# A graph attention layer: the one-hot of nodes by edges compared on VectorE instead of transposed on TensorE

## The edit

`hotT` is no longer made from `hot` by TensorE and ScalarE. SyncE loads the window's `dst` into all 128 partitions, and VectorE compares it with each partition's node number. `sel`, one column of `hotT`, is copied by ScalarE. The gathers of the first two windows no longer wait for the table: they fetch only the x half of the rows from x itself during the head, and the head computes their h half with eight more steps of transpose, projection and addition. SyncE's loop is written out in full. Some pieces are put in another order for the last window, and PE gets a wait there.

```diff
+        dst_all = [sb(f"dst_all{k}", [P, W], I32) for k in range(2)]
+    EARLY_STEPS = [(w, c) for w in range(2) for c in range(NC)]
+    HEAD_STEPS = len(STEPS) + len(EARLY_STEPS)
...
+            def load_dst_all(b):
+                sp.dma_start(dst_all[b.two][:, :], dst[bass.ds(edge_at(b), W)].rearrange("(a w) -> a w", a=1)
+                             .to_broadcast([P, W])).then_inc(dst_all_in[b.two], 16)
...
@@ gpsimd
+            for b in (at_block(0, n) for n in range(2)):
+                pool.wait_ge(index_in[b.four], 32)
+                for c, tiles in enumerate(CHUNKS):
+                    for g in tiles:
+                        pool.indirect_dma_start(got[b.four][:, g, D:2 * D], None, x,
+                                                bass.IndirectOffsetOnAxis(ap=src_i[b.four][:, g:g + 1], axis=0))\
+                            .then_inc(gathered[b.four][c], 16)
...
-                if not exists(b):
+                if not exists(b) or not follows(b, 2):
                     return
@@ scalar, step
+                    copy_sel(b)
                     tanh(b, 0)
                     tanh(b, 1)
                 if exists(nxt):
                     split_h(nxt, 0)
-                    copy_hot(nxt, 0)
...
                     split_h(nxt, 1)
-                    copy_hot(nxt, 1)
@@ tensor
+            def transpose_early(s):
+                w, c = EARLY_STEPS[s - len(STEPS)]
+                pe.wait_ge(gathered[w][c], 16 * len(CHUNKS[c]))
+                pe.wait_ge(xT_sb, s - 1)
+                for k, g in enumerate(CHUNKS[c]):
+                    last = pe.transpose(ps_hd[s % 2][0:D, k * P:(k + 1) * P], got[w][:, g, D:2 * D], ident[:, :])
+                last.then_inc(xT_ps, 1)
...
-                if exists(nxt):
-                    transpose_hot(nxt, 0)
-                    transpose_hot(nxt, 1)
@@ vector
+            def place_nodes(b):
+                dve.wait_ge(dst_all_in[b.two], (b.twos + 1) * 16)
+                if follows(b, 1):
+                    dve.wait_ge(hotT_built[NP - 1], b.n)
+                column = node_all[:, b.n:b.n + 1] if b.known else node_all[:, bass.ds(b.n, 1)]
+                chain("node", dve.tensor_copy(node[:, :], column), b)
+
+            def build_hotT(b, p):
+                a, z = piece(p)
...
+                dve.tensor_scalar(hotT[b.two][:, a:z, :],
+                                  dst_all[b.two][:, :].rearrange("p (e g) -> p g e", g=TILES)[:, a:z, :],
+                                  node[:, 0:1], None, ALU.is_equal).then_inc(hotT_built[p], 1)
@@ vector, step
                 if exists(third):
                     finish_nodes(third)
+                if exists(nxt):
+                    place_nodes(nxt)
+                    build_hotT(nxt, 0)
                 if exists(b):
                     add(b, 2)
                     dot(b, 1)
-                if exists(before):
+                if exists(before) and not final(before):
                     dve.wait_ge(xw_in[before.four], (before.fours + 1) * 16)
                     neighbours(before, xw[before.four][:, :])
                 if exists(nxt):
                     split_h(nxt, 1)
+                    build_hotT(nxt, 1)
                 if exists(b):
                     add(b, 3)
                     dot(b, 2)
```

More of the change, by code:

```diff
@@ L162, in gnn_layer @@
         raw = [sb(f"raw{k}", [P, TILES]) for k in range(2)]
+        dst_all = [sb(f"dst_all{k}", [P, W], I32) for k in range(2)]
+        node = sb("node", [P, 1])
+        node_all = sb("node_all", [P, WINDOWS])
         base = sb("base", [P, 1])
@@ L230, in gnn_layer @@
         ps_hd = [bank(f"ps_hd{k}") for k in range(NP)]
-        ps_hot = [bank(f"ps_hot{k}", BF16) for k in range(NP)]
         ps_row = bank("ps_row")
@@ L291, in gnn_layer @@
         hot_built = by_chunk("hot_built")
-        hot_ps = by_piece("hot_ps")
-        hot_sb = by_piece("hot_sb")
+        hotT_built = by_piece("hotT_built")
+        dst_all_in = [sem(f"dst_all_in{k}") for k in range(2)]
+        sel_set = sem("sel_set")
+        node_set = sem("node_set")
+        g_new_done = sem("g_new_done")
         hd_ready = by_piece("hd_ready")
@@ L314, in gnn_layer @@
         own = {name: sem(f"dve_{name}") for name in
-               ("rel", "base", "score", "fwd", "bwd", "row", "gap", "first", "last",
+               ("rel", "base", "node", "score", "fwd", "bwd", "row", "gap", "first", "last",
                 "sum", "den", "rden", "z1", "z2", "y", "bn", "aggr", "rstd", "own")}
@@ L326, in gnn_layer @@
         g_args, g_exps = arg_done, weights_done[0]
-        g_sent_done, g_sums_ps, g_new_done = row_done, back_ps, hot_ps[0]
+        g_sent_done, g_sums_ps = row_done, back_ps
         g_own = own["rel"]
@@ L338, in gnn_layer, with head_shape @@
         block = ctx.enter_context(nc.Block())
+        def head_shape(s):
+            if s < len(STEPS):
+                return P, len(STEPS[s]) * D
+            return D, len(CHUNKS[EARLY_STEPS[s - len(STEPS)][1]]) * P
         def pipeline(e, step):
@@ L361, in edge_at, with final @@
             return E - W if b.known and b.n == FINAL else b.n * W
+        def final(b):
+            return b.known and b.n == FINAL
         def follows(b, n):
@@ L444, in base_at @@
             def base_at(b):
-                return sp.value_load(base_i[0:1, b.n:b.n + 1] if b.known else base_i[0:1, bass.ds(b.n, 1)],
-                                     min_val=0, max_val=N - P)
+                return sp.value_load(base_i[0:1, b.n:b.n + 1], min_val=0, max_val=N - P)
             def load_edges(b):
@@ L487, in step @@
             def step(third, before, prev, b, nxt, ahead):
-                stores_at = base_at(third) if exists(third) else None
-                nodes_at = base_at(b) if exists(b) else None
-                h_at = base_at(ahead) if exists(ahead) and follows(ahead, 2) else None
+                if exists(ahead) and follows(ahead, 2):
+                    bases_at[ahead.n] = base_at(ahead)
                 if exists(nxt):
                     if follows(nxt, 2):
-                        sp.wait_ge(consts, 5)
                         sp.wait_ge(scored[NC - 1], nxt.n - 1)
@@ L503, in step @@
                     if follows(b, BUFS):
-                        sp.wait_ge(consts, 5)
                         sp.wait_ge(y_done, b.n - (BUFS - 1))
-                    load_nodes(b, nodes_at)
+                    load_nodes(b, bases_at[b.n])
                 if exists(ahead) and follows(ahead, 2):
-                    sp.wait_ge(consts, 5)
                     sp.wait_ge(h_left_set, ahead.n - 1)
                     load_indices(ahead)
-                    load_h(ahead, h_at)
+                    load_h(ahead, bases_at[ahead.n])
+                    sp.wait_ge(hotT_built[NP - 1], ahead.n - 1)
+                    load_dst_all(ahead)
                 if exists(third):
-                    store_nodes(third, stores_at)
+                    store_nodes(third, bases_at.pop(third.n))
             def general_tile(t):
@@ L549, in _ @@
                 sp.wait_ge(table_out, 16 * (len(STEPS) + 1))
+                bases_at = {n: base_at(at_block(0, n)) for n in range(2)}
                 for n in range(2):
-                    load_h(at_block(0, n), base_at(at_block(0, n)))
-                pipeline(sp, step)
+                    load_dst_all(at_block(0, n))
+                    load_h(at_block(0, n), bases_at[n])
+                for n in range(-1, WINDOWS + 3):
+                    step(*(at_block(0, n + j) for j in (-3, -2, -1, 0, 1, 2)))
                 sp.wait_ge(stored, 16 * (WINDOWS + 1))
@@ L644, in copy_xT @@
             def copy_xT(s):
-                n = len(STEPS[s]) * D
+                p, n = head_shape(s)
                 act.wait_ge(xT_ps, s + 1)
@@ L650, in copy_xT @@
                     act.wait_ge(h_ps, s - 1)
-                act.activation(xT[s % 2][:, 0:n], ps_hd[s % 2][:, 0:n], ACT.Copy).then_inc(xT_sb, 1)
+                act.activation(xT[s % 2][0:p, 0:n], ps_hd[s % 2][0:p, 0:n], ACT.Copy).then_inc(xT_sb, 1)
             def place_x(k):
@@ L657, in place_x @@
                 act.activation(hx[:, a:z, D:2 * D], x_piece[k][:, :, :], ACT.Copy).then_inc(x_set, 1)
-            for s in range(len(STEPS)):
+            for s in range(HEAD_STEPS):
                 copy_xT(s)
@@ L664, in _, with copy_sel @@
             act.activation(w12T[:, :], ps_misc[:, 0:D], ACT.Copy).then_inc(w_sb, 1)
[L666 to L679, removed]
+            def copy_sel(b):
+                act.wait_ge(hotT_built[NP - 1], b.n + 1)
+                if follows(b, BUFS):
+                    act.wait_ge(carry_ps, b.n - (BUFS - 1))
+                act.activation(sel[b.four][:, :], hotT[b.two][:, TILES - 1, P - 1:P], ACT.Copy).then_inc(sel_set, 1)
             def split_h(b, part):
@@ L760, in step @@
                     split_h(nxt, 1)
-                    copy_hot(nxt, 1)
                 if exists(prev):
                     weigh(prev, 1)
```

(72 more changed lines are left out.)

## The program it belongs to

```python
h_trans = x @ Watt_w.T + Watt_b
e_raw = sum(h_trans[dst] * tanh(h_trans[src] + e_r), axis=-1)      # one score per edge
e_ij = leaky_relu(e_raw / 8)
exp_e = exp(e_ij - segment_max(e_ij, dst)[dst])
alpha = exp_e / (segment_sum(exp_e, dst)[dst] + 1e-9)
h_neigh = segment_sum(x[src] * alpha, dst)
h_out = leaky_relu((x + h_neigh) @ W1.T + b1 + (x * h_neigh) @ W2.T + b2)
out = layernorm(x + h_out)
```

## Baseline

| | |
|---|---|
| time, median of 3 runs | 2168.87 us (2167.82 to 2169.14) |
| the profiled execution | 2168.31 us, span 2166.5 us |
| busy: PE / DVE / ACT / POOL | 1521.9 / 1283.0 / 1400.4 / 1585.3 us |
| chain that ended last | POOL 72%, issue 24%, DMA 1%, PE 1%, DVE 1% |
| first gather starts | 42.67 us, after 40.84 us of idle time, released by the write of the table |
| DMA, mean over the span | 87 GB/s |
| granted TensorE clock, mean | 0.522 |

### One profiled run, no edit

The page is one execution under the profiler, slowest core; times in us unless marked ns, Lnnn a source line. Parts: engine busy times, 40 slices in busy tenths (PEclk is TensorE's granted clock), DMA queues, the critical chain, the costliest instruction groups (busy, mean ns, idle before and its releaser), DMA issues.

```text
span 2166.5 us, 45039 instructions
## 1 busy us (share of the span) xinstructions
PE 1521.9 (70%) x11357; PEld 1324.1 (61%) x11357; DVE 1283.0 (59%) x7377; ACT 1400.4 (65%) x3896; POOL 1585.3 (73%) x1674
## 2 busy tenths in 40 slices
PE   5576767777776777777667777777777777677775
PEld 4465666666666666666666666666666666666664
DVE  3456665555566656566666555666656556666664
ACT  3466666666666666666666666666666666666665
POOL 1777777777777777777777777777777777777773
PEclk7555555555555555555555555555555555555555
DMA  6323333332333333333333332333333323333331
GB/s 229 86 76 87 86 86 86 86 84 78 84 87 86 85 85 86 79 82 85 86 86 86 86 84 77 86 85 87 86 86 86 84 76 87 84 87 86 86 86 28
DMA packets 169471, 187.56 MB, mean 87 GB/s; under 512 B 126210, under 2 KB 126422, under 8 KB 169443
## 3 DMA queue, kind: packets, MB, share of 16 engines
q0 software_dynamic: 53280, 109.22, 19.3%
q1 hardware_dynamic: 115185, 77.11, 12.9%
q10 hardware_dynamic: 978, 0.91, 0.1%
HBM read 177.02 MB, written 10.07 MB: 86 GB/s over the span
## 4 chain that ended last, share of the span: by engine, by line
POOL 72%; issue 24%; DMA 1%; PE 1%; POOLq 1%; DVE 1%; ACT 0%; ACTq 0%; SPq 0%; DVEq 0%
POOL got L582 72%; DMA weight<-in_dst 1%; PE ps_acc L905 1%; POOLq L580 0%; POOLq L347 0%; PE ps_spare L818 0%; DMA table<-hx 0%; DMA got<-table,src_i 0%; ACT weight L726 0%; DVE hx L1048 0%; DVE hotT L1009 0%; DVE falls L1011 0%; DMA y_old<-out 0%; ACTq L632 0%; PE ps_hd L807 0%
## 5 line engine op out<-in xcount | busy, mean ns | idle before, releaser
L582 POOL DMA_INDIRECT got<-table,src_i x1665 | 1584.3, 952 | 548.1 <-issue 506.6
L905 PE MATMUL ps_acc<-got,weight 128*128 128x65 f32 x3330 | 795.2, 423 | 295.3 <-ACT weight L726 169.0
L905 PEld LDWEIGHTS ps_acc<-got,weight 128*128 128x128 f32 x3330 | 735.2, 329 | 370.4 <-DVE sums L1178 315.5
L696 ACT ACTIVATE edge<-edge 128x256 f32<-128x256 f32 (+1 forms) x444 | 176.9, 399 | 568.6 <-DVE edge L1117 534.1
L726 ACT ACTIVATE weight<-hot,arg 128x128 f32<-128x128 bf16 x1665 | 506.4, 385 | 4.9 <-DVE arg L1165 4.9
L1128 DVE CUSTOM_DVE_ANT_0 edge<-edge,ps_hd 128x64 f32<-128x64 f32 x1665 | 268.2, 214 | 125.5 <-ACT edge L696 124.0
L847 PE MATMUL ps_hot<-ident,hot 128*128 128x128 bf16 x1665 | 209.9, 302 | 186.7 <-DVE hot L1106 185.2
L862 PEld LDWEIGHTS ps_hd<-h,hotT 128*128 128x128 bf16 x4995 | 314.4, 135 | 22.3 <-issue 4.3
L1117 DVE TENSOR_TENSOR edge<-edge,got 128x256 f32<-128x256 f32 (+1 forms) x444 | 181.8, 410 | 227.6 <-DMA got<-table,src_i 222.4
L862 PE MATMUL ps_hd<-h,hotT 128*128 128x64 bf16 x4995 | 310.4, 242 | 5.4 <-DVE h L1097 5.4
L847 PEld LDWEIGHTS ps_hot<-ident,hot 128*128 128x128 bf16 x1665 | 153.2, 136 | 223.3 <-DVE hot L1106 221.4
(11 more groups left out here) (117 smaller groups left out, 1393.3 us busy)
## 6 DMA issues: line engine op xcount, KB each, us to landing
edge<-in_edge_attr SPq DMA_DIRECT2D x111, 480.0 KB
got<-table,src_i POOLq DMA_INDIRECT x1665, 2.5
table<-hx SPq DMA_DIRECT2D x12, 512.0 KB
hw<-table SPq DMA_DIRECT2D x111, 32.0 KB
xw<-in_x SPq DMA_DIRECT2D x111, 32.0 KB
out<-y_out SPq DMA_DIRECT2D x111, 32.0 KB
x_piece<-in_x SPq DMA_DIRECT2D x3, 768.0 KB, 7.1
row_i<-in_dst SPq DMA_DIRECT2D x110, 1.0 KB
```

What stands on the lines that cost most here:

```text
L582: pool.indirect_dma_start(got[b.four][:, g, 0:2 * D], None, table, bass.IndirectOffsetOnAxis(ap=src_i[b.four][:, g:g + 1], axis=0))\
L696: act.activation(edge[b.two][:, a:z, :], edge[b.two][:, a:z, :], ACT.Tanh).then_inc(tanh_done[c], 1)
L905: last = pe.matmul(a_sum, weight[:, g, :], got[b.four][:, g, D:2 * D + 1], start=(g == 0), stop=(g == TILES - 1))
```

## Timing with the edit

New time over old: 1.0693, so slower.

The changed kernel takes 2319.15 us (2317.54 to 2322.45, 8 runs) against 2169.23 us for the kernel before on the same chip: a ratio of 1.0693, 95% interval 1.0681 to 1.0704. That is 150 us more, three times what was forecast, and outside the range.

What follows compares the result with a forecast made beforehand. GpSimd was taken to bound the kernel before, VectorE after: 111 x 0.5 = 56 us more, less about 5 us at the end, with the early gathers' lead unused, gives about 2218 us, range 2127 to 2290.

Steps and rivals of the forecast that it cites:

- GpSimd is left behind by VectorE: VectorE's loop per window grows from 18.1 to 19.4 us, over GpSimd's 18.8, so VectorE becomes the bound; slower: 0.66.
- the one wait that nothing hides: VectorE's 0.80 us wait for gathered rows before the later sums: the only free part of the 18.89 us between sums.
- The compare of 1024 columns at about 1.1 us: VectorE's first compare, ahead of the sums and not free: about 1.1 us, scaled from 1699 int32 columns in 1.93 us.
- the second compare hides behind ScalarE's deviation: VectorE's compare of 896 columns falls into the hidden 1.29 us wait before the 2.71 us deviation wait, so is free.
- the loop takes 19.4 us, 0.5 over GpSimd's pace: VectorE's loop per window: 18.1 + 0.2 for the small copy + 1.1 for the first compare; over 111 windows 56 us more.
- The whole 37 us: First 30 gathers moved into GpSimd's idle head: 30 x 1.25 = 37 us off its path, if GpSimd stays the bound.
- the other side's gain: If the first compare takes 0.4 us or less, or VectorE has more slack: about 2130 us; faster by over 0.2%: 0.27.
- About 5 us off at the end: Reordering the last steps at the kernel's end takes off about 5 us.
- No cost from GpSimd's side: GpSimd's gathers were counted at 0.952 us each with about 0.30 us of issue between, about 18.8 us a window.
- The load of dst into all partitions costs nothing: 0.98 MB per window on DMA engines busy a third of the time was expected to cost nothing.

## Review

### Why the prediction had the direction and the mechanism, and missed the size by a factor of three

- **Main cause of the 150 us (49 were forecast).** VectorE's loop from one window's sums to the next became the bound in place of GpSimd's gathers. Over 111 windows it takes 19.37 us in place of 18.84, 59 us, because a compare stands in front of the sums. The other 91 us are the turns: VectorE's program runs the windows in a loop of four, and at 25 of its jumps back it stood still for 4.1 us in place of 0.46. With VectorE's windows written out, so that nothing jumps back, and nothing else changed, the kernel took 2198.97 us, 120 us less. The waits alone don't make the loss: in the changed kernel with 150 instructions that never run put ahead of the loop (2321.84 us), moving the first compare behind the sums with all turn waits left (104.2 us) gave 2220.74 us, 101 us less. Either cure takes most of the loss, because the waits count only on an engine that has no slack.
- **GpSimd is left behind by VectorE: right.** The prediction had VectorE's loop at 18.1 us before the change and 19.4 us after it, over GpSimd's 18.8. The kernel before, once its loop was no longer paced by GpSimd (75 instructions that never run, put ahead of the loop), showed 18.15 us from one copy of the sums to the next, 18.3 us in the median; the changed kernel shows 19.37 us in windows without a turn. The method (the period from sums to sums less the one wait that nothing hides) held. The sum then took 0.5 us over GpSimd's pace where its own 19.4 less 18.8 gives 0.6; measured are 0.53.
- **The compare of 1024 columns at about 1.1 us: it took 1.10 us, in part by luck.** It was estimated from a compare of 1699 int32 columns side by side at 1.93 us, 1.13 ns a column. The compares of this change read every 15th element, and that pace held for neither: 1.08 ns a column with 8 tiles, 1.93 with 7. Had the one with 7 tiles stood in front, the estimate would have been 0.7 us short. That the second compare hides behind ScalarE's deviation held even so: a wait of 2.46 us was still left in front of the reciprocal.
- **The step that failed: "the loop takes 19.4 us, 0.5 over GpSimd's pace", taken for every window.** The sum has no term for the turns. One window of the kernel before was read for it, without a turn in it; a turn there would have shown 0.46 us (12.4 us in 27 places). In the changed kernel it is 4.1 us, 25 times, 91 us more. That this can come from where the code lies, with no new work at all, shows in the kernel before: 75 instructions that never run, put ahead of its loop, brought 25 waits (77.9 us) and took it from 2169.90 to 2193.74 us, while the packets for instructions rose from 18 to 143. The Trainium skill, "Runtime: NRT & Kernel Launch", section "Instruction fetch mechanics", says that "a taken branch whose target isn't in the current 2-page window forces a DMA fetch of the target page before execution can continue". The extra packets and the place of the waits agree. What made the changed kernel's loop lie badly, its 370 instructions in place of 345 or its new address, isn't settled; a move by 150 instructions left it at 2321.84 us. With compare and dst load taken out and the rest of the change kept, the loop had 345 instructions, lay 256 further on than before, and its turns cost 12.8 us in 27 places.
- **"The whole 37 us" for the early gathers, as the other side's gain: too large.** With the compare taken out again and the rest of the change kept, the kernel took 2152.51 us, 17 us under the kernel before: 14 us by the earlier start of the third window's gathers, 3 us behind the last gather. In the changed kernel GpSimd finished the early gathers at 43.7 us and then waited 20.8 us for the third window's indices. Whether an earlier index load gives the other 20 us wasn't tried.
- **About 5 us off at the end: too large as far as is known.** Those 3 us behind the last gather (29.5 in place of 32.4 us) are what the run without the compare shows; in the changed kernel the end was not separated.
- **No cost from GpSimd's side: missed, though hidden in this result.** The prediction kept 0.952 us per gather. In the changed kernel they took 982 ns, off the path: 1.28 us in the mean for the 159 that overlap the compare of 8 tiles, 0.94 us for the 219 that overlap only the one of 7. With the compare behind the sums, where GpSimd is the bound again, they took 994 ns. That is 69 us over 1635 gathers, and that kernel was 68 us slower than the one without compare, with GpSimd's idle time nearly the same (516.1 and 520.9 us). With the compare of 8 tiles cut into 7 and 1 and VectorE written out they took 954 ns, and the kernel 2151.18 us. The Trainium skill, "SBUF — State Buffer", section "SBUF: two separate sides", states that the port pair which VectorE and GpSimd share is an exclusive lock, taken by a VectorE instruction in a two-port mode. The traces agree as far as they go: a gather of 1.57 us where it met the compare of 8 tiles, 0.94 us beside the compare of 7 tiles.
- **The load of dst into all partitions costs nothing: held.** With it, and with the compares behind the sums and cut to odd numbers of tiles, the kernel took 2151.18 us; without it and without any compare 2152.51 us. The mean DMA rate was 138 GB/s with it and 87 without.

### What to carry to other kernels

Before work is moved onto an engine that isn't the bound, write down its loop with the hidden waits taken out; an engine 0.7 us under the pace of 18.8 has no room for 1.1 us in front of the result that others wait for, but here had room for nearly 4 us behind it (two compares of 1.73 us, one of a single tile and the small copy). Look at the turns of its program's loop and at the packets of the instruction queue, before the change and again after it: when an engine runs close to the bound, its turns are part of its work and can change by microseconds through an edit elsewhere. The trace before could not show it here, its turns cost 0.46 us each. If a gain starts on one engine's early start, follow the next thing that engine waits for, here the indices of the third window.

### What was not expected of the hardware

- Fewer elements took longer: the compare of 896 columns 1.73 us (1.93 ns per column), the compare of 1024 columns 1.10 us (1.08 ns per column), both reading every 15th int32 of the same tile. The first has 7 tiles, the second 8. The Trainium skill, "Vector Engine (DVE) Microarchitecture Reference", section "5.1 Performance modes — why throughput varies by op and dtype", lists an even outermost count of the operands as one way into the mode with two read ports, and an odd count as another if source and destination match in size. The even 8 and the odd 7 agree with the two paces if the 7 counts as no match (7 rows read, one run of 896 written); no run here shows how that is counted.
- The faster form isn't free for others: gathers of GpSimd that meet it take up to 1.8 us in place of 0.94, those that meet only the slower form 0.94 as ever. With GpSimd as the bound, the slower form (7 tiles, then 1) went with the faster kernel.
- Instructions that are never executed, 75 of them, cost 1.1% of the kernel before, by where they push a loop.
